# Softmax kernel with two attention maps: VectorE blends the exponentials of every unit, normalisation on ScalarE, ternary weights made at a wider spacing

### What does this kernel compute?

```python
# x: (2, 1024, 512), 16 heads of 32, HIDDEN = 1365; all f32
q1, k1, q2, k2, v = (heads(x @ w.T) for w in (q1_w, k1_w, q2_w, k2_w, v_w))
attn1 = softmax(q1 @ k1^T / sqrt(32)); attn2 = softmax(q2 @ k2^T / sqrt(32))
out = (attn1 - lam[head] * attn2) @ v            # (B, S, 512)
x = layernorm(x + out @ o_w.T)
def ternary(w): s = mean(|w|); return clip(round(w / s), -1, 1) * s
g = silu(x @ ternary(w1).T) * (x @ ternary(w3).T)
return layernorm(x + g @ ternary(w2).T)
```

### Which lines change?

GpSimd's two instructions per unit become one of VectorE, whose coefficient is a product over three numbers (sum of map 0, reciprocal of the sum of map 1, minus lambda). The replication of the four reciprocals moves from GpSimd to VectorE. Layer norm's last step moves from GpSimd to ScalarE. The attention output is split into its high and low part when it is made (ScalarE, VectorE) and stored as two; before, it was stored whole and split after loading. The absolute sums come at one chunk a unit from unit 5 instead of two in three units from 3, the totals at unit 31 instead of 44, and the ternary chunks every 2.5 units, the comparison one unit ahead of the rest, instead of every 1.75 units in one go. The tiles begin 8 units later. The first stack is loaded by halves, one map at a time.

```diff
 PERIOD = 12
 HEAD_JOBS = 6
 FIRST_X1_SLOT = 45
-TILE0 = 104
+TILE0 = 112
 TERN_CHUNKS = 8
 N_TERN = KC * HP
 CHUNK = N_TERN // TERN_CHUNKS
-TOTAL_SLOT = 44
-END = UNITS + 6
+TOTAL_SLOT = 31
+END = UNITS + 8
 
 
 def is_pv_slot(s):
...
@@ -127,7 +125,7 @@
 
 
 def blended_by_vector(n):
-    return False
+    return n >= 0
 
 
...
         if n >= E_RING and a == 0:
             act.wait_ge(flipped[1], n - E_RING + 1)
         nc.scalar.activation(e[:, n % E_RING, a, :], score_bank[a].rearrange("p b k -> p (b k)"), ACT.Exp,
-                             bias=nmax[:, a, n % 2:n % 2 + 1], accum_out=sums[:, n % SUMS, a:a + 1]).then_inc(exped[a], 1)
+                             bias=nmax[:, a, n % 2:n % 2 + 1],
+                             accum_out=sums2[:, n % SUMS:n % SUMS + 1] if a else factors[:, n % (NG * STEP), 0:1]).then_inc(exped[a], 1)
 
     def evacuate(act, n, t):
...
@@ -578,18 +575,31 @@
         nc.scalar.activation(ffn.g_hi[:, 2 * g:2 * g + w // P, :].rearrange("p c t -> p (c t)"), side_bank(s)[:, 256:256 + w],
                              ACT.Copy).then_inc(g_hi_ok, 1)
 
-    def split_o_hi(act, t):
-        act.wait_ge(o_in, 32 * t + 32)
-        if t:
-            act.wait_ge(projected, t)
-        nc.scalar.activation(tok.o_hi[:].rearrange("p c t -> p (c t)"), tok.o_raw[:].rearrange("p c t -> p (c t)"),
-                             ACT.Copy).then_inc(o_hi_ok, 1)
+    def take_o_hi(act, s, qn):
+        act.wait_ge(o_ready, qn + 1)
+        if s in Y_HALF:
+            act.wait_ge(y_lo_ok, 2 * Y_HALF[s][0] + Y_HALF[s][1] + 1)
+        if s == TOTAL_SLOT:
+            act.wait_ge(reduced, 1)
+        if qn >= 2:
+            act.wait_ge(o_stored[qn % 2], 32 * (qn // 2))
+        nc.scalar.activation(o_hi[:, qn % 2, :], pv_bank, ACT.Copy).then_inc(o_hi_ok, 1)
+
+    def normalise(act, t, ln):
+        dst = ffn.y[:, t % 2, :] if ln == 0 else ffn.fin[:]
+        act.wait_ge(shifted[ln], t + 1)
+        if ln == 0 and t >= 2:
+            act.wait_ge(step[1], 2 * (t - 2) + 1)
+        if ln == 1 and t:
+            act.wait_ge(out_stored, 16 * t)
+        nc.scalar.activation(dst, ffn.z[:, ln, :], ACT.Identity, bias=shift[:, ln:ln + 1],
+                             scale=rstd[:, ln:ln + 1]).then_inc(y_ok if ln == 0 else fin_ok, 1)
 
     def split_wo_hi(act, c):
-        act.wait_ge(wo_in[c % 2], 16 * (c // 2 + 1))
+        act.wait_ge(wo_in, 16 * (c + 1))
         if c == 0:
             act.wait_ge(product, V_JOBS_DONE)
-        nc.scalar.activation(ffn.wo_hi[:, c, :], wo_raw[:, c % 2, :], ACT.Copy).then_inc(wo_hi_ok, 1)
+        nc.scalar.activation(ffn.wo_hi[:, c, :], wo_raw[:], ACT.Copy).then_inc(wo_hi_ok, 1)
 
     def scalar_take(act, s):
         if s not in SLOT:
...
@@ -634,8 +646,10 @@
                 if u == wo_at(c):
                     split_wo_hi(act, c)
             for t in range(NTILE):
-                if u == out_slot(t) - 1:
-                    split_o_hi(act, t)
+                if u == out_slot(t) + 3:
+                    normalise(act, t, 0)
+                if u == tile_base(t) + PERIOD + 4:
+                    normalise(act, t, 1)
 
 
 
...
                                 negate=True).then_inc(maxed[a], 1)
 
     def invert(dve, n):
-        m = n % SUMS
+        m, f = n % SUMS, n % (NG * STEP)
         for a in range(2):
             dve.wait_ge(exped[a], n + 1)
-        nc.vector.reciprocal(rsum2[:, m:m + 1], sums[:, m, 1:2]).then_inc(inverted2, 1)
+        nc.vector.reciprocal(factors[:, f, 1:2], sums2[:, m:m + 1]).then_inc(inverted2, 1)
         if n % G == G - 1:
-            nc.vector.reciprocal(rsum[:, m - G + 1:m + 1], sums[:, m - G + 1:m + 1, 0]).then_inc(inverted, 1)
+            nc.vector.reciprocal(rsum[:, m - G + 1:m + 1], factors[:, f - G + 1:f + 1, 0]).then_inc(inverted, 1)
+        dve.wait_ge(inverted2, n + 1)
+        nc.vector.tensor_reduce(coef[:, m:m + 1], factors[:, f, :], axis=AX.X, op=ALU.mult).then_inc(weighted, 1)
+
+    def replicate(dve, qn):
+        m = G * qn % SUMS
+        dve.wait_ge(inverted, qn + 1)
+        if qn >= 2:
+            dve.wait_ge(rep_flipped, qn - 1)
+        nc.vector.tensor_reduce(rep[:, qn % 2], rsum[:, m:m + G].unsqueeze(2).unsqueeze(3).to_broadcast([P, G, DH, 1]),
+                                axis=AX.X, op=ALU.add).then_inc(rep_ready, 1)
 
     def blend_dve(dve, n):
-        m, k = n % SUMS, n + 1 - POOL_UNITS[n + 1]
-        dve.wait_ge(inverted2, n + 1)
-        nc.vector.scalar_tensor_tensor(ratio[:, m:m + 1], sums[:, m, 0:1], nlam[:, n // STEP % NG * G + n % G:n // STEP % NG * G + n % G + 1],
-                                       rsum2[:, m:m + 1], ALU.mult, ALU.mult).then_inc(weighed_dve, 1)
-        dve.wait_ge(weighed_dve, k)
-        nc.vector.scalar_tensor_tensor(e[:, n % E_RING, 0, :], e[:, n % E_RING, 1, :], ratio[:, m:m + 1], e[:, n % E_RING, 0, :],
-                                       ALU.mult, ALU.add).then_inc(blended_dve, 1)
+        dve.wait_ge(weighted, n + 1)
+        nc.vector.scalar_tensor_tensor(e[:, n % E_RING, 0, :], e[:, n % E_RING, 1, :], coef[:, n % SUMS:n % SUMS + 1],
+                                       e[:, n % E_RING, 0, :], ALU.mult, ALU.add).then_inc(blended_dve, 1)
 
     def split_x_lo(dve, b, c):
         dve.wait_ge(x_hi_ok, KC * b + c + 1)
@@ -680,9 +700,11 @@
             dve.wait_ge(y_hi_ok, 2 * Y_HALF[s][0] + Y_HALF[s][1] + 1)
         dve.wait_ge(pv_done, qn + 1)
         dve.wait_ge(rT_ready, qn + 1)
-        if qn >= 2:
-            dve.wait_ge(o_stored[qn % 2], 16 * (qn // 2))
-        nc.vector.tensor_tensor(o_out[:, qn % 2, :], pv_bank, rT[:], ALU.mult).then_inc(o_ready, 1)
+        nc.vector.tensor_tensor(pv_bank, pv_bank, rT[:], ALU.mult).then_inc(o_ready, 1)
+
+    def take_o_lo(dve, qn):
+        dve.wait_ge(o_hi_ok, qn + 1)
+        nc.vector.tensor_tensor(o_lo[:, qn % 2, :], pv_bank, o_hi[:, qn % 2, :].bitcast(F32), ALU.subtract).then_inc(o_lo_ok, 1)
 
     def take_y_lo(dve, s):
...
@@ -752,10 +774,13 @@
             dve.wait_ge(facs_ok, k + 1)
             nc.vector.tensor_tensor(facs[:, 1:2], facs[:, 1:2], half[:, k, 0:1], ALU.mult).then_inc(facs_ok, 1)
 
-    def make_ternary(dve, k):
+    def compare(dve, k):
         w, n = k // TERN_CHUNKS, 3 * TERN_CHUNKS + k
         dve.wait_ge(raw_in[n % 3], 16 * (n // 3 + 1))
         nc.vector.tensor_scalar(tern.below[:], tern.raw[:, n % 3, :], half[:, w, 1:2], None, ALU.is_lt).then_inc(compared, 1)
+
+    def make_ternary(dve, k):
+        w, n = k // TERN_CHUNKS, 3 * TERN_CHUNKS + k
         dve.wait_ge(compared, k + 1)
         if k >= 2:
             dve.wait_ge(tern_stored[k % 2], 16 * (k // 2))
@@ -770,6 +795,8 @@
             scale_o(dve, s, k)
             if s in Y_HALF:
                 take_y_lo(dve, s)
+            if s == TOTAL_SLOT:
+                take_totals(dve)
         elif kind == "projection":
             take_lo(dve, k, side_bank(s))
         elif kind == "out":
...
@@ -794,20 +819,25 @@
                 if a == 0:
                     if u - 2 in SLOT and SLOT[u - 2][0] == "hidden":
                         gate_lo(dve, u - 2, *SLOT[u - 2][1:])
+                    if u - 2 in SLOT and SLOT[u - 2][0] == "pv":
+                        take_o_lo(dve, SLOT[u - 2][1])
                     if 1 <= u <= UNITS:
                         invert(dve, u - 1)
+                        if u % G == 0:
+                            replicate(dve, u // G - 1)
             vector_take(dve, u - 1)
             if 1 <= u <= UNITS and blended_by_vector(u - 1):
                 blend_dve(dve, u - 1)
-            if u in (FIRST_X1_SLOT, FIRST_X1_SLOT + 1):
-                for c in range(2):
-                    split_x_lo(dve, 1, 2 * (u - FIRST_X1_SLOT) + c)
+            if FIRST_X1_SLOT <= u < FIRST_X1_SLOT + KC:
+                split_x_lo(dve, 1, u - FIRST_X1_SLOT)
             for c in range(KC):
                 if u == wo_at(c) + 1:
                     split_wo_lo(dve, c)
             for k in range(3 * TERN_CHUNKS):
                 if u == sum_at(k):
                     sum_chunk(dve, k)
+                if u == tern_at(k) - 1:
+                    compare(dve, k)
                 if u == tern_at(k):
                     make_ternary(dve, k)
 
...
         nc.gpsimd.tensor_tensor(proj.w_lo[:, r].rearrange("p c f -> p (c f)"), proj.w_raw[:, r].rearrange("p c f -> p (c f)"),
                                 proj.w_hi[:, r].rearrange("p c f -> p (c f)").bitcast(F32), ALU.subtract).then_inc(w_lo_ok, 1)
 
-    def replicate(pool, qn):
-        m = G * qn % SUMS
-        pool.wait_ge(inverted, qn + 1)
-        if qn >= 2:
-            pool.wait_ge(rep_flipped, qn - 1)
-        nc.gpsimd.tensor_tensor(rep[:, qn % 2], rsum[:, m:m + G].unsqueeze(2).to_broadcast([P, G, DH]),
-                                ones[:].rearrange("p (h d) -> p h d", d=DH), ALU.mult).then_inc(rep_ready, 1)
-
     def blend_pool(pool, n):
-        m, k, head = n % SUMS, POOL_UNITS[n + 1], n // STEP % NG * G + n % G
```

(142 more changed lines are left out.)

34 lines of the change are left out of this document (9 added, 25 removed).

### What did one profiled run look like?

How to read it: one execution, slowest core, us unless ns; L and a number is a source line. 1 busy time by engine, 2 the same in 40 slices (tenths; PEclk the granted TensorE clock), 3 DMA queues, 4 the chain that set the end, 5 groups by cost and what they waited for, 6 DMA issues and landing times. The chain is left out here.

```text
span 1422.1 us, 30194 instructions
## 1 busy us (share of the span) xinstructions
PE 1237.5 (87%) x11410; PEld 970.4 (68%) x11410; DVE 973.5 (68%) x1481; ACT 1002.3 (70%) x1935; POOL 1127.2 (79%) x978
## 2 busy tenths in 40 slices
PE   5799999998778879889889898898898898997597
PEld 4687877786666668567767777777677676675443
DVE  2476776788888886667767777677677776784333
ACT  3487786766666668778878787787787886986120
POOL 1498887767777869889999999999999998999021
PEclk9799999999999999999999999999999999998799
DMA  5859485855864946824251516061616052420100
GB/s 189 224 182 268 160 236 157 223 154 170 221 195 144 251 153 172 262 68 104 58 130 52 120 37 152 25 153 42 145 35 160 27 120 59 109 59 12 62 0 30
DMA packets 113759, 182.08 MB, mean 128 GB/s; under 512 B 12880, under 2 KB 54864, under 8 KB 113232
## 3 DMA queue, kind: packets, MB, share of 16 engines
q1 hardware_dynamic: 113616, 180.15, 47.0%
HBM read 129.64 MB, written 50.46 MB: 127 GB/s over the span
## 5 line engine op out<-in xcount | busy, mean ns | idle before, releaser
L644 DVE TENSOR_REDUCE nmax<-psum 128x1 f32<-128x1024 f32 x512 | 623.5, 1219 | 271.7 <-PE psum L375 270.6
L517 ACT ACTIVATE e<-psum,nmax 128x1024 f32<-128x1024 f32 x512 | 572.6, 1118 | 265.2 <-DVE nmax L644 259.1
L838 POOL TENSOR_TENSOR e<-e 128x1024 f32<-128x1024 f32 x256 | 607.9, 2375 | 21.4
L375 PE MATMUL psum<-k_st,q_st 96*128 96x512 f32 x1024 | 373.6, 447 | 85.6 <-ACT e L517 62.2
L388 PE MATMUL psum<-ident,e 128*128 128x128 f32 x2048 | 324.1, 282 | 51.6 <-POOL e L838 51.5
L388 PEld LDWEIGHTS psum<-ident,e 128*128 128x128 f32 x2048 | 261.5, 145 | 135.5 <-POOL e L838 61.6
L835 POOL TENSOR_SCALAR e<-e,ratio,nlam 128x1024 f32<-128x1024 f32 x256 | 307.2, 1200 | 26.6
L524 ACT ACTIVATE mixT<-psum 128x512 f32<-128x512 f32 x512 | 304.8, 595 | 30.1 <-PE psum L388 30.1
L375 PEld LDWEIGHTS psum<-k_st,q_st 96*128 96x128 f32 x1024 | 174.9, 199 | 136.2 <-ACT e L517 61.0
L833 POOL TENSOR_TENSOR ratio<-sums,rsum 128x1 f32<-128x1 f32 x256 | 48.8, 190 | 136.5 <-DVE rsum L651 135.4
L424 PE MATMUL psum<-mixT,v_st 128*32 128x128 f32 x4096 | 143.8, 283 | 2.2 <-ACT mixT L524 0.9
(11 more groups left out here) (106 smaller groups left out, 1311.2 us busy)
## 6 DMA issues: line engine op xcount, KB each, us to landing
k_st<-qk_parts SPq DMA_DIRECT2D x192, 256.0 KB, 6.9
q_st<-qk_parts SPq DMA_DIRECT2D x192, 128.0 KB, 5.3
q_raw<-in_wff SPq DMA_DIRECT2D x48, 352.0 KB, 4.2
qk_parts<-p_out_lo SPq DMA_DIRECT2D x64, 256.0 KB, 2.5
qk_parts<-p_out_hi SPq DMA_DIRECT2D x64, 256.0 KB, 2.9
p_w_raw<-in_w SPq DMA_DIRECT2D x40, 256.0 KB, 3.4
v_st<-v_rows SPq DMA_DIRECT2D x16, 512.0 KB, 4.3
w_ternary<-q_tern SPq DMA_DIRECT2D x24, 176.0 KB, 2.4
```

Source lines behind the costliest of these rows:

```text
L375: last = nc.tensor.matmul(score_bank[a][:, kb, :], q_st[:, h, a, q * P:(q + 1) * P], k_st[:, h, a, kb * 512:(kb + 1) * 512], start=True, s ...
L517: nc.scalar.activation(e[:, n % E_RING, a, :], score_bank[a].rearrange("p b k -> p (b k)"), ACT.Exp, bias=nmax[:, a, n % 2:n % 2 + 1], acc ...
L644: nc.vector.tensor_reduce(nmax[:, a, n % 2:n % 2 + 1], score_bank[a], axis=AX.XY, op=ALU.max, negate=True).then_inc(maxed[a], 1)
L838: nc.gpsimd.tensor_tensor(e[:, n % E_RING, 0, :], e[:, n % E_RING, 0, :], e[:, n % E_RING, 1, :], ALU.add).then_inc(blended_pool, 1)
```

### What were the times without the change?

| | |
|---|---|
| time, median of 3 | 1420.71 us |
| profiled execution | 1423.95 us, its span 1422.1 us |
| PE, weight load (PEld) busy | 1237.5 us (87%), 970.4 us (68%) |
| DVE (VectorE) busy | 973.5 us (68%) |
| ACT (ScalarE) busy | 1002.3 us (70%) |
| POOL (GpSimd) busy | 1127.2 us (79%) |
| mean granted TensorE clock | 0.946 |

### What happened to the run time?

The kernel now needs 7.1% more time.

The changed kernel takes 1522.24 us (median of four runs, 1520.83 to 1528.15) against 1421.47 us in the same session: ratio 1.0715, 95% interval 1.0683 to 1.0746. Its profiled span is 1519.0 us against 1422.1. The first maximum starts at 40.5 us (before: 42.4) and the last at 1403.6 (before: 1304.3), so the whole loss lies inside the loop: 1363 us from first to last maximum instead of 1262.

The account below looks back on a forecast made before the run. Late, VectorE was taken as the fullest engine, some 4.5 us a unit against TensorE's 4.1. Terms: 1420.7 + 18 (late) - 26 (middle) + 4 (first stretch) - 5 (head, tail) = 1412 us, between 1380 and 1446.

Parts of the forecast that it names:

- in-order waits: Late, 590 to 1240 us: waits between VectorE and TensorE leave perhaps 4.7 us a unit against 4.6.
- The load added to VectorE: Per unit on VectorE: blend about 1.15 us, small product 0.17, quarters of replication and low part 0.14; +1.45 in all.
- Turning that into occupancy: Late, VectorE's busy 3.3 us a unit becomes 4.75 with 1.45 added, some 4.5 of real occupancy after overlap.
- The first stretch: Early units, where TensorE is busy 128 of 130 us: a loss of about 4 us.
- The middle stretch: 200 to 590 us: ternary steps fall to about 1.7 us together; 70 units go from 5.5 to about 5.15 us, -26 us.
- The strongest way to the other side: VectorE's waits paid in full: 4.85 us a unit late, at most 15 won in the middle, about 1440 us; slower 0.37.
- The sum for the late stretch: 590 to 1240 us: 4.7 us a unit against 4.6, put at about +18 us over 140 units.
- Head and tail: First stacks loaded by halves give about 3 us back; the tail, without its split of the outputs, 2.

### Why was the prediction wrong?

The main cause of the loss is the blend on VectorE, and it acts twice: it fills VectorE, and it stands in a chain of waits that closes on itself once a unit. With the blend alone put back on GpSimd the changed kernel took 1355.3 us; with the blend on VectorE but ahead of its part of the side job, 1440.0; as changed, 1522.2. So everything else gained 66 us (from 1421.5), VectorE's occupancy cost 85 (net of what the quicker ternary weights give back) and the chain of waits, the ring, another 82.

The first maximum of a unit, by unit number, tells where (start in us, from the timelines):

| unit | before | as changed | blend ahead of the side job's part | blend back on GpSimd |
|---|---|---|---|---|
| 0 | 42.4 | 40.5 | 42.2 | 41.1 |
| 34 | 211.7 | 240.4 | 226.8 | 215.7 |
| 104 | 604.2 | 630.3 | 595.0 | 592.4 |
| 255 | 1301.7 | 1401.8 | 1323.3 | 1234.5 |

Against the kernel before, the changed one lost 31 us over the first 34 units (forecast: a loss of 4), gained 3 over the next 70 (forecast: a gain of 26) and lost 74 over the last 151 (forecast: a loss of 18 over 140). Once the blend stands ahead of the side job's part, the three are a loss of 15, a gain of 24 and a loss of 31. Of the 110 us between the forecast of 1412 and the measured 1522, then, 82 are the ring and 28 the rest.

- **The step that failed is the in-order waits.** I allowed 0.2 us a unit late and next to nothing early, as waits between VectorE and TensorE, and did not walk the chain. VectorE's wait for TensorE's scores in fact all but vanished (271.7 to 28.1 us). The waits that count are for ScalarE, and they lie in a ring: first maximum, its exponential, ScalarE's move of a transposed half, ScalarE's part of the side job, VectorE's part, the blend of the unit before, the next first maximum. In one unit each it took 5.34 us late and 6.06 us early (there with a chunk of the absolute sums behind the blend). VectorE waits in it (0.40 and 0.86 us) with a blend ready behind the wait. Taking ScalarE's 0.6 us move out of the ring, with nothing changed on VectorE, gave 1440.5 us instead of 1522.2.
- **The load added to VectorE was nearly right, with two errors that cancel.** I put it at 1.45 us a unit. Late, VectorE's busy time went from 3.33 us a unit (375.1 us for 112.5 units) to 4.71 (597.5 us for 127), that is +1.38. The blend took 1274 ns where I had estimated 1150; the durations of the added instructions come to some 1.57 us a unit (blend 1.27, coefficient 0.16, a quarter each of the replication and of the low part of the attention output, 0.14). That is two and a half instructions more a unit, and in busy time each counts some 0.08 us less than it lasts, as it overlaps its neighbour.
- **Turning that into occupancy was too low.** From 4.75 us a unit, 3.3 of them read as busy time, I took 0.25 off because back-to-back instructions overlap. The engine's busy time has each moment once already: the groups of VectorE before add up to about 1039 us, its busy time is 973.5. Only the added 1.45 us, a sum of single durations, wanted a deduction, of about 0.2, and its blend was 0.12 too short. In the run with the blend moved ahead VectorE was busy 4.61 us a unit and a unit took 4.8 us (500.4 us and 217 maxima in 520 us); I had 4.5. A late unit in the kernel before took 4.62, so VectorE as the fullest engine meant a loss of 31 us there even with the ring opened. The Trainium skill, in "Perfetto Trace Analysis", section Identifying the Most-Contended Engine, holds occupancy to be a fair measure of distance from the limit for VectorE; the trace agrees, with 96% busy late in the two runs at 1440 us.
- **The first stretch, where I saw a loss of 4 us,** went from 4.73 to 5.78 us a unit between 70 and 200 us. Before the change TensorE was busy 128 of 130 us there, and I took it that nothing else could come to set the pace; after, it was busy 109. What binds before an engine gets 1.4 us more a unit says nothing of what binds after.
- **The middle stretch was right in mechanism and lost in the ring.** I took the two steps that make the ternary weights to speed up with GpSimd quiet, to about 1.7 us together. The comparison went from 1896 to 581 ns and the second step from 1346 to 1032. I forecast a gain of 26 us over 70 units; with the blend ahead of the side job's part it was 24, as changed 3.
- **The strongest way to the other side** named the kind of cause (VectorE in order between score banks and exponentials, each wait paid in full) but priced it at 4.85 us a unit late and 1440 us. That is the price of occupancy alone, 4.8 us a unit; the ring came on top. That its total equals the 1440.0 measured with the ring opened is in part luck: it has a gain of 15 in the middle where that run has 24, and a loss of 4 early where that run has 15.
- **The sum for the late stretch** has a slip: 0.1 us a unit (4.7 against 4.6) over 140 units is 14 us, where 18 is written; from the unrounded 4.56 us (130 us for 28.5 units) it is 20.
- **Head and tail** moved as forecast: the first maximum starts 1.9 us earlier (forecast 3), and from the last maximum to the end it is 115.4 us instead of 117.8 (forecast 2 less).

The forecast had no term for what the rest gives late, and it is the largest part of the 66 us: with the blend back on GpSimd the first 34 units lose 5 us, the next 70 gain 16 and the last 151 gain 55. The trace before shows a stall that is gone there. Once in the 12 units of a tile GpSimd does both layer norms' last steps between two blends, the next blend comes late, and TensorE stands still for it:

```profile
848.13 2.08 POOL L852 TENSOR_SCALAR f_fin<-f_z,mv,rstd 128x512 f32<-128x512 f32 x1
...
851.12 2.08 POOL L852 TENSOR_SCALAR f_y<-f_z,mv,rstd 128x512 f32<-128x512 f32 x1
...
857.15 1.12 PE L388 MATMUL psum<-ident,e 128*128 128x128 f32 x4 [4.12 <-POOL e L838]
```

Such a unit took 9 to 10.4 us, most of its neighbours about 4.1. With layer norm's last step on ScalarE and the blend on GpSimd, TensorE waits for no blend from 720 to 1240 us, and the longest unit of a tile there takes about 5.6 us. The move of layer norm alone was not run, so how the 66 us divide stays open.

### What carries over to other kernels?

Before giving an engine new work, find the closed chain from one unit to the next and write down its links start to start: where that chain sets the pace, a new instruction placed between a wait for another engine and the step which that engine waits for adds its length to the unit; the same instruction placed ahead of the wait adds only its occupancy (here 82 us of 1522 for a swap of two steps in VectorE's program). Work that is ready stands ahead of work that waits. And an engine's busy time already has each moment once, so it is compared with the period as it is; durations of single instructions, added to it, have not.

### What did the runs show of the hardware?

- VectorE's comparison of 128x704 f32 from SBUF with a scalar took 579 to 598 ns on average with GpSimd nearly empty and 1679 to 1896 ns with GpSimd blending every unit. The plain sum of the same 704 elements took 875 to 880 ns either way.
- The second step, with two SBUF inputs, took 943 to 1253 ns on average with GpSimd nearly empty and 1346 to 1918 ns beside its blends. The average hides two lengths: in the changed kernel 22 of the 24 took 0.94 to 0.95 us, and the other two 1.96 and 1.98 us; those two began 0.26 us after a subtraction on GpSimd with two SBUF inputs had begun (382.08 us after 381.82, 429.21 after 428.95). In the kernel before with only the blend moved, 8 of the 24 took 1.84 to 1.86 us, and all 8 began 0.26 to 0.53 us after such a subtraction.
- The Trainium skill's page "SBUF — State Buffer", section Who interferes with whom, says that VectorE and GpSimd share one pair of ports, that VectorE takes it in its two-port modes and needs the read side of it with two SBUF inputs, and that on this chip a reduction never contends; all three kinds of row above agree.
- The page "VectorE: DVE Perf Modes" of the Trainium skill, section The perf-mode tier table, has f32 tensor_scalar from SBUF at twice and tensor_tensor at the plain rate. The comparison at 581 ns for 704 elements against the reduction's 880 goes the way of the first, at a ratio of 1.5; the blend, two f32 tensors from SBUF, took 1274 ns for 1024 elements and 741 for 512, so 533 ns for 512 more, or 1.04 ns an element.
- The maxima and the exponentials kept their lengths in all runs (1211 to 1219 ns and about 1.12 us on average): nothing in the loss comes from slower maxima or exponentials.
